# Latent scores in the projections' PSUM bank, and a new schedule for the nine projection pieces

## The diff under test

The latent scores are written to and read from bank 5, the projections' bank. The latent product no longer waits for the reads of the units before it, but for the eviction of the last piece. The local score products at residue 3 wait for the reads up to the unit before the latent one. The pieces are computed on steps 3, 5, 8, 10, 13, 14, 15, 18 and 19 of a group instead of 3, 5, 7, ..., 19, and each waits for the reads of the last latent unit.

```diff
--- before.py
+++ after.py
@@ -226,7 +226,7 @@
 
 
 
-            PIECES = {2 + 2 * p + k: (p, k) for p in range(9) for k in range(KD)}
+            PIECES = {k: (p, KD - 1) for p, k in enumerate((3, 5, 8, 10, 13, 14, 15, 18, 19))}
 
             def piece(k):
 
@@ -237,6 +237,16 @@
             NPC, FV = 9, 5
             PA = (2, 4, 5, 6, 7, 8)
             pa_before = lambda p: sum(1 for q in PA if q < p)
+
+            def last_piece(k):
+
+                for j in range(k - 1, 0, -1):
+                    s, p, _ = piece(j)
+                    if p is not None:
+                        return s, p
+                return None, None
+
+            last_latent = lambda k: k - (k - 2) % UN
             pd_before = lambda p: p - pa_before(p)
 
             def at(it, per, v):
@@ -611,12 +621,17 @@
                                     pe.wait_ge(m["prev_k"], s_)
                                 else:
                                     pe.wait_ge(m["consts"], 1)
-                            if k and k % UN not in SECOND:
-                                pe.wait_ge(m["s_rd"], 2 * k)
+                            if k and k % UN in FIRST:
+                                pe.wait_ge(m["s_rd"], 2 * (k - 1) if k % UN else 2 * k)
                             if u < 0:
+                                ps, p = last_piece(k)
+                                if p in PA:
+                                    pe.wait_ge(m["proj_a"], len(PA) * ps + pa_before(p) + 1)
+                                elif p is not None:
+                                    pe.wait_ge(m["proj_d"], (NPC - len(PA)) * ps + pd_before(p) + 1)
                                 nl = seen(t)
                                 lat = lmask[:, NL - 2 - 2 * t:][:, 0:nl]
-                                dst = bank[0][:, 0:GH * nl].rearrange("p (h n) -> p h n", h=GH)
+                                dst = bank[5][:, 0:GH * nl].rearrange("p (h n) -> p h n", h=GH)
                                 T.matmul(dst, ident_b[:],
                                          lat.rearrange("p (o n) -> p o n", o=1).broadcast_to([P, GH, nl]), start=True, stop=False)
                                 T.matmul(dst, gqt[:, b, P * i:P * i + P], gkbd[:, :, 0:nl],
@@ -670,6 +685,7 @@
                                 pe.wait_ge(m["proj_a"], len(PA) * s1 + pa_before(p1_) + 1)
                             else:
                                 pe.wait_ge(m["proj_d"], (NPC - len(PA)) * s1 + pd_before(p1_) + 1)
+                            pe.wait_ge(m["s_rd"], 2 * last_latent(k) + 2)
                             for part in range(KD):
                                 if p == 0:
                                     pe.wait_ge(m["x_lo"], 2 * ps + part + 1)
@@ -923,7 +939,7 @@
                             v.wait_ge(m["s_ps"], k + 2 if k % UN in FIRST else k + 1)
                             if u < 0:
                                 nl = seen(t)
-                                src = bank[0][:, 0:GH * nl].rearrange("p (h n) -> p h n", h=GH)
+                                src = bank[5][:, 0:GH * nl].rearrange("p (h n) -> p h n", h=GH)
                                 V.tensor_reduce(lmx8[:], src, AX.X, ALU.max).then_inc(m["mx_done"], 1)
                                 v.wait_ge(m["mx_done"], t + 1)
                                 V.tensor_tensor(sub[k % 2].rearrange("p a b -> p (a b)")[:, 0:GH * nl].rearrange("p (h n) -> p h n", h=GH), src,
```

## The computation

```python
xn = layernorm(x)                      # x: 4096 rows of 256
Q, K, V = xn @ wq, xn @ wk, xn @ wv    # 16 heads of 16; window of 64 back
local = softmax(mask(Q K^T / 4)) V
GQ = xn @ wgq                          # 8 latent heads of 16
GK, GV = pool(xn @ wgk), pool(xn @ wgv)     # 64 latents
rem = (softmax(mask(GQ GK^T / 4)) GV) @ r_out_w
out = (sigmoid(gl(Q)) * local + sigmoid(gr(Q)) * rem) @ w_out
y = x + out + moe(xn)                  # expert 0 for every row, and one of 7 more
```

## Where the time went without the edit

| what | value |
|---|---|
| median of the runs | 1122.8 us |
| the profiled execution's own time | 1122.89 us |
| its span | 1121.2 us |
| mean granted TensorE clock | 0.982 |
| TensorE (PE) busy over the span | 1031.6 us, 92% |
| VectorE (DVE) busy | 594.5 us, 53% |
| ScalarE (ACT) busy | 538.3 us, 48% |
| GpSimd (POOL) busy | 458.8 us, 41% |

### Profiler output for the unedited kernel

The page is one execution under the profiler, slowest core; times in us unless marked ns, Lnnn a source line. Parts: engine busy times, 40 slices in busy tenths (PEclk is TensorE's granted clock), DMA queues, the critical chain, the costliest instruction groups (busy, mean ns, idle before and its releaser), DMA issues. The chain is left out here.

```text
span 1121.2 us, 27795 instructions
## 1 busy us (share of the span) xinstructions
PE 1031.6 (92%) x9640; PEld 856.2 (76%) x9641; DVE 594.5 (53%) x2167; ACT 538.3 (48%) x1735; POOL 458.8 (41%) x409
## 2 busy tenths in 40 slices
PE   5977898988989888689999999999998999999998
PEld 5855666666666665478888888888887888888887
DVE  7667767667676768623333333333332444544444
ACT  2245988989888888622222222222222223332332
POOL 8532987455444547743427071643601111001110
PEclk9988999999999999989999999999998999999999
DMA  8291433101010012143031313404001110111110
GB/s 282 75 329 48 129 120 97 24 9 31 9 24 17 16 23 96 37 150 141 28 140 44 125 41 127 140 28 140 28 15 43 57 58 26 40 47 56 56 38 19
DMA packets 53613, 82.77 MB, mean 74 GB/s; under 512 B 6032, under 2 KB 43024, under 8 KB 53264
## 3 DMA queue, kind: packets, MB, share of 16 engines
q1 hardware_dynamic: 39696, 43.80, 12.5%
q0 software_dynamic: 9600, 33.56, 8.5%
q10 hardware_dynamic: 4224, 4.19, 1.1%
HBM read 48.51 MB, written 26.74 MB: 67 GB/s over the span
## 5 line engine op out<-in xcount | busy, mean ns | idle before, releaser
L1207 PE MATMUL bank<-weights,fxh 128*128 x608 | 168.2, 399 | 1.3 <-DVE fxl L1259 1.2
L1363 PE MATMUL bank<-exh,weights 128*128 128x512 f32 x512 | 160.2, 394 | 2.8 <-PEq L1095 2.8
L1345 POOL DMA_INDIRECT gat<-yg_rows,slot x32 | 30.3, 948 | 245.6 <-DVE acc L1425 204.3
L1207 PEld LDWEIGHTS bank<-weights,fxh 128*128 128x128 f32 x608 | 112.5, 190 | 23.3 <-issue 1.8
L933 DVE CUSTOM_DVE_ANT_0 wraw<-bank,mask 128x128 f32<-128x128 f32 x512 | 117.6, 286 | 21.1 <-PE bank L630 20.5
L1264 DVE TENSOR_TENSOR hs<-sl,bank 128x512 f32<-128x512 f32 x76 | 52.3, 688 | 137.1 <-ACT sl L1131 137.0
L432 POOL TENSOR_TENSOR wraw<-wraw,fs 128x512 f32<-128x512 f32 (+1 forms) x80 | 80.0, 1000 | 92.7 <-DVE fs L955 74.8
L1131 ACT ACTIVATE sl<-bank 128x512 f32<-128x512 f32 x76 | 45.5, 599 | 146.9 <-PE bank L1207 146.9
L1226 PE MATMUL bank<-weights,hth 128*128 x608 | 113.6, 288 | 2.2 <-DVE htl L1271 2.2
L1363 PEld LDWEIGHTS bank<-exh,weights 128*128 128x128 f32 x512 | 97.0, 191 | 23.1 <-issue 3.0
L432 POOL TENSOR_TENSOR prob<-prob,fs 128x512 f32<-128x512 f32 (+1 forms) x80 | 80.0, 1001 | 75.7 <-DVE fs L955 61.5
(11 more groups left out here) (235 smaller groups left out, 2335.7 us busy)
## 6 DMA issues: line engine op xcount, KB each, us to landing
st<-in_w_t POOLq DMA_DIRECT2D x21, 1024.0 KB, 7.7
vs<-v SPq DMA_DIRECT2D x64, 96.0 KB, 2.2
xg_rows<-zrow SPq DMA_DIRECT2D x1, 4864.0 KB, 17.2
xin<-xg_rows SPq DMA_DIRECT2D x38, 128.0 KB, 2.0
yg_rows<-ysb SPq DMA_DIRECT2D x38, 128.0 KB, 1.7
acc<-in_x SPq DMA_DIRECT2D x8, 512.0 KB, 5.2
xn_rows<-xn_t ACTq DMA_DIRECT2D x8, 512.0 KB, 3.3
xn_cols<-xnt SPq DMA_DIRECT2D x1, 4096.0 KB, 11.9
```

The costliest lines, as they stand in the source:

```text
L1207: last_ = T.matmul(bank[2 * q + ab][:], st_[:, k, :], wt[:, bass.ds(par, 1), k, ab, 512 * q:512 * q + 512].rearrange("p o f -> p (o f)"), ...
L1363: last_ = T.matmul(bank[2 * (c % 2) + ab][:], wt[:, B0, k, ab, P * c:P * c + P], xs[:, k, :], start=(n == 0), stop=(n == 3 * KD - 1))
```

## A guess before measuring

TensorE and ScalarE together were taken to set the attention's pace; half of 19.8 us of removed waits, 10 us, less 2 us of new waits gave 8 us, so 1114.5 us, range 1105 to 1123.

## Timing with the edit

The edit saved 0.84% of the run time.

| what | before | after |
|---|---|---|
| median of the runs | 1122.07 us (4 runs) | 1111.4 us (4 runs, 1106.06 to 1112.85) |
| ratio of the times | | 0.9916, 95% interval 0.9889 to 0.9944 |
| the profiled execution's own time | 1122.89 us | 1111.31 us |
| its span | 1121.2 us | 1109.5 us |
| PE / DVE / ACT busy over the span | 1031.6 / 594.5 / 538.3 us | 1029.1 / 596.9 / 537.5 us |

The kernel became faster by 0.84%, about 9.4 us; the two medians are 10.7 us apart. The busy times moved by under 3 us: what changed is idle time.

What follows compares the result with a forecast made beforehand.

Steps and rivals of the forecast that it cites:

- The score products' wait goes away and is the gain: Attention: score products of units 3 and 4 stop waiting for VectorE's latent-score subtraction, 15.7 us of TensorE in 19 places.
- Half of the removed 19.8 us arrives: Attention: of TensorE's two removed waits, 15.7 and 4.1 us, together 19.8 us, 10 us reaches the kernel's time.
- The cost of the new waits and places is 1 to 3 us: Attention, bank 5: neighbouring pieces on steps 13, 14, 15 wait for each other's eviction, only 1 to 3 us.
- The latent product's own wait (4.1 us) gives half: Attention: the latent product's wait for the reads of unit 1, 4.1 us in 13 places, goes; half the total arrives.
- ScalarE has little more slack than the 33 us of its waits, and TensorE will stop for it: Attention: ScalarE's 32.9 us of transpose waits shrink; TensorE then stops for transposes' inputs or unit 4's reads (3.0 us, growing).
- The stage behind starts that much earlier and is itself unchanged: Stage after the attention: starts earlier by the predicted 8 us gain and is itself unchanged.
- The way to a slower kernel, crowded pieces at 22 us,: Steps 13 to 15, 18 to 19: TensorE stops for ScalarE's evictions, 22 us lost against 20 won, 1126 us; slower 0.13.

## Afterwards

### Why the prediction held, and where its terms were off

**The main cause.** The kernel became faster, 1111.4 us against 1122.07 (ratio 0.9916, 0.9889 to 0.9944), mainly because TensorE's local score products no longer wait for VectorE's second pass over the latent scores. With that one wait put back and all else as changed the ratio was 1.0002 (0.9983 to 1.002): nothing of the gain was left, and the wait showed as 31.7 us of TensorE's idle time against 0.2 us. Two smaller terms nearly cancel: the pieces' new places alone cost 0.87%, and the latent product's freed wait gives 0.33 to 0.85% back.

**The forecast was 1114.5 us, within 1105 to 1123, faster.** The time lies in the range, 3 us under the point; the forecast's own sum, 1122.8 less 8, is 1114.8. The mechanism was right, and the closeness of the number is partly luck, as the second and third points show. Point by point:

- *The score products' wait goes away and is the gain.* Right, as above. It was read from the waits of the kernel before, where its row was 19.5 us (15.7 in the stretch read).
- *Half of the removed 19.8 us arrives.* The share was about right, the amount was not. In the new order of the pieces the two waits would have been 31.6 + 10.6 = 42.2 us between 64 and 480 us, as the kernel with the new places alone shows, where the old order had 19.5 + 8.2 = 27.7 us, because the pieces on steps 7 and 17, which used to fill the first of them, were moved away. From that kernel (ratio 1.0087) to the changed one (0.9916) 1.71% was won, 19.2 us, or 0.45 of the 42.2. In one profiled execution of each, the stretch from the first score products to the routed experts shrank from 421.0 to 404.0 us, 17.0 us or 0.40.
- *The cost of the new waits and places is 1 to 3 us.* This term was mis-sized the most. Alone, the new places cost 9.7 us (1.0087, 1.006 to 1.0115). The prediction looked for the cost between neighbouring pieces, and there it is small: the changed kernel's one row of a piece waiting for the piece before is 0.3 us. The cost was the lost filling of the waits. So 19.2 less 9.7 us stands where the forecast had 10 less 2: both terms were too small, and the two errors nearly cancelled.
- *The two parts were summed as if independent.* They are not. The places alone cost 0.87%, the bank with its waits alone costs 0.61% (1.0039 to 1.0083), both together win 0.84%. With the bank and waits alone, a piece on the latent unit's own step waits for VectorE's reads: 16.1 us in 14 steps. The changed kernel keeps pieces off those steps.
- *The latent product's own wait (4.1 us) gives half.* Put back alone, it left the ratio at 0.9949 (0.9929 to 0.9969), some 3.7 us above the changed kernel, for a row of 9.1 us; the intervals overlap. The profiled stretch grew by 4.6 us. Both are 0.4 to 0.5 of the row, which is larger than the forecast's because the new order makes the wait longer.
- *ScalarE has little more slack than the 33 us of its waits, and TensorE will stop for it.* In part. TensorE's waits for ScalarE's copies of the transposes went from 2.8 to 21.5 us between 64 and 480 us. ScalarE's own waits did not shrink as foreseen: 32.9 us before and 31.5 us after, between 110 and 450 us. The other wait that was named, of the score products for VectorE's reads of unit 4, stayed at 3.0 us in that stretch. With one more small copy in each of 160 units ScalarE was busy 11.8 us longer in the kernel before and 11.5 us longer in the changed one, and the kernels took 3.4 and 3.9 us longer: about a third each time, in place of nearly all if ScalarE had become the limit. A wait on an engine is not proof that its work is the limit. TensorE's eleven largest rows of waits together fell only from 60.1 to 48.8 us.
- *The stage behind starts that much earlier and is itself unchanged.* It started 8.1 us earlier (472.2 against 480.3 us), but the profiled execution ended 11.7 us earlier. The other 3.6 us fall in unchanged code and go with TensorE's granted clock; whether the change brings them with it is not shown (last section).
- *The way to a slower kernel, crowded pieces at 22 us,* did not come: 0.3 us. Its price was set too high as well. The new places have three pairs of neighbours (13 and 14, 14 and 15, 18 and 19), not four, which at 0.8 us in seven groups is 17 us; and 22 lost against 20 won gives 1124.8 us, not 1126.

**Where the gain lies** was not forecast. In the first sixteen tiles the latent scores have 256 columns and each of VectorE's two passes takes 0.42 us; in the rest 512 columns and 0.69 us. Eight tiles of the first kind took 94.4 us before and 95.2 us after, eight of the second kind 101.1 and 96.3 us. With the wait put back TensorE stood 5.1 us in a stretch of 100 us of the first kind and 9.3 us in one of the second, yet it cost 0.7 us in eight narrow tiles and 6.3 us in eight wide ones: of the short waits little reached the end. What bounds the narrow tiles was not isolated. The extra ScalarE copies, about 2.9 us of busy time in eight tiles (40/160 of the 11.5 to 11.8 us), took eight narrow tiles to 95.1 us in the kernel before and 96.5 us in the changed one, and no run changed TensorE's or GpSimd's part. That stays open, and so does why between 0.40 and 0.45 of the removed waits arrived.

Why the pieces have to wait for the latent reads at all is a matter of the bank. The Trainium skill, "PSUM — Partial Sum Buffer", section "PSUM bank collisions raise a hardware error", has it that two engines may not touch one bank in the same quadrant of partitions at once, at whatever columns, and that waits have to be set by bank. No run here shows such a collision. By that rule a piece in bank 5 needs its wait for the latent reads, and what the wait costs depends on the step: 16.1 us with pieces on the latent units' steps, and no row of its own in the changed kernel, which has none there.

### What to carry to other kernels

When a resource is given to another user, look at the steps on which both would need it: here the move of the scores lost 0.61% with the old schedule and won 0.84% with a schedule that keeps the two apart, while that schedule alone lost 0.87%. A wait's row counts only what nothing fills: if the change also moves the filling, the wait's worth must be taken from the new order, where the two waits here were 42.2 us and not 27.7. When one thing put back undoes a whole gain, it need not be the only cause: here two other terms, 0.87% lost and 0.33 to 0.85% won, nearly cancelled. And before an engine is called the limit because others wait for it, give it more work and see how much arrives; take the size of the dose from the engine's busy time and not from the sum of the durations, which here were 11.5 and 27.7 us.

### What the runs showed of the hardware

Of the 11.7 us between the profiled spans 3.6 us came in unchanged code, around the passage from the routed experts to expert 0. The windows, before:

```profile
core 0: us, PE busy (x) PEld busy (x) DVE busy (x) ACT busy (x) POOL busy (x), PEclk, DMA share, GB/s
800.00:848.00 48.00, 43.28 (x266) 38.86 (x265) 16.74 (x28) 11.90 (x22) 10.51 (x3) 0.96 0.06 20
848.00:900.00 52.00, 51.72 (x260) 44.52 (x261) 22.00 (x34) 16.43 (x27) 7.68 (x8) 0.94 0.17 51
```

and after, the same stretches of work, 10 us earlier:

```profile
790.00:838.00 48.00, 43.00 (x277) 38.60 (x276) 16.99 (x29) 11.90 (x22) 11.64 (x3) 1.00 0.07 22
838.00:890.00 52.00, 52.00 (x268) 44.82 (x269) 22.69 (x35) 17.36 (x28) 7.68 (x8) 0.97 0.16 51
```

In the 48 us up to expert 0 TensorE was busy for 43 us in both kernels. The granted clock was at the lower of its two levels (1.2 instead of 2.4 GHz) for part of the time in both, but for longer before. An estimate from these rows is 0.04 x 48 + 0.06 x 52 = 5.0 us of lost clock before against 0.03 x 52 = 1.6 us after, a difference of 3.4 us that fits the 3.6.

From the first load of the routed experts to the end the same code took 640.9 us in the kernel before and 637.3 us in the changed one. It took 640.8 us in the kernel before with the extra ScalarE copies, and 637.1 to 637.9 us in the five others, among them the new places alone (637.9 us, the slowest kernel) and the bank with its waits alone (637.3 us). So no single part of the change is needed for the shorter time, and it does not go with a faster attention. Whether the kernel before always has the longer one is not shown: each value is one execution, and the spans of the kernel before went from 1113.8 to 1123.3 us at mean granted clocks of 0.979 to 0.988.

A ScalarE copy of a single element took 173 to 177 ns by its record in all 160 places, yet the next instruction could start 0.08 us after it, and 160 such copies added only 11.5 to 11.8 us to ScalarE's busy time.
